# Attention scores of two heads in the two 64-row halves of TensorE, in steps of two PSUM banks

## The diff under test

The two heads of a pair now lie in rows 0 to 63 and 64 to 127, 48 rows of stacked parts each (the product of the two low parts is gone), with two rows for the maxima behind them. The stacks of all 8 pairs are held at once instead of 4, and are loaded by six transfers for a pair instead of two. Four heads (a quad) take five steps, and a step fills two banks, one for each head of the pair; each side has just these two banks. The products of the two heads are issued one right after the other, then one mask product for each bank, over one or two diagonal blocks. One instruction of ScalarE takes the exponential of both banks, and one reduction of VectorE takes both heads. A slot now has a step of one side: even slots the exponentials', odd slots the maxima's, 8 steps ahead. The other work of the turn is laid out anew over the 40 slots, GpSimd's work is spread over slots, and the residual is loaded into another buffer.

```diff
-    SR = 96
-    SLOTS = 4
+    HALF = 64
+    SR = 3 * HD
     PTS = 20
-    UNITS = 5
+    QSTEPS = 5
+    STEPS = NQUAD * QSTEPS
+    LEAD = 8
+    TURN = 2 * STEPS
...
-        banks = [psum(f"bank{i}") for i in range(8)]
+        mx = ctx.enter_context(nc.psum_tensor("mx", [P, 2, T], F32))
+        st = ctx.enter_context(nc.psum_tensor("st", [P, 2, T], F32))
+        banks = [psum(f"bank{i}") for i in range(4)] + [mx[:, 0, :], mx[:, 1, :], st[:, 0, :], st[:, 1, :]]
...
-            qS, kS = sb("qS", [P, SLOTS, 2, T], F32R), sb("kS", [P, SLOTS, 2, T], F32R)
+            qS, kS = sb("qS", [P, NPAIR, T], F32R), sb("kS", [P, NPAIR, T], F32R)
...
-            MT = 1
-            FRONT = {"zt": [1, 1], "in": [3, 5, 7, 9, 11, 12, 13, 14], "ht": [0, 0], "gate": [19],
-                     "qk": [2, 4, 6, 8], "v": [26, 27, 28, 29], "qt": [15, 16, 17, 18], "out": [22, 24]}
-            ODD = {"pv-": [0], "ot-": [3], "t-": [7, 9], "wo-": [12, 17], "pv": [14, 25, 34], "ot": [22, 28, 37],
-                   "mt": [UNITS * p + MT for p in range(NPAIR)]}
-            SILU, Y, STATS_OUT, X1, HZ, STATS, NORM = 17, 20, 27, 29, 35, 36, 39
-            GUESS, NEWTON, SCALE = 10, (11, 11), 12
+            FRONT = {"zt": [4, 4], "in": [7, 8, 9, 10, 11, 12, 13, 14], "ht": [0, 0], "gate": [20],
+                     "qk": [2, 3, 5, 6], "v": [28, 29, 30, 31], "qt": [11, 12, 15, 15], "out": [24, 26]}
+            ODD = {"pv-": [1], "ot-": [6], "t-": [8, 10], "wo-": [12, 17], "pv": [13, 22, 32], "ot": [16, 26, 36],
+                   "mt": [5, 15, 25, 35]}
+            SILU, Y, STATS_OUT, X1, HZ, STATS, NORM = 18, 22, 28, 30, 37, 38, 3
+            GUESS, NEWTON, SCALE = 8, (8, 9), 9
+            PLACE_V, MAKE_U, PRODUCTS, SCALE_OUT, LOAD_X, SCALES_X1, STORE_X1, SCALES_X = 2, (5, 6, 7, 8, 9, 10), 19, 29, 33, 34, 36, 39
...
-            def units(descending):
+            def steps(descending):
...
                 w = (lambda i: (i + 1) * P) if descending else (lambda j: (NT - j) * P)
                 full, three, two, one = (3, 2, 1, 0) if descending else (0, 1, 2, 3)
                 res = []
-                for h in range(2):
-                    res.append([(h, full, 0, w(full))])
-                    res.append([(h, three, 0, w(three)), (h, one, w(three), w(one))])
-                res.append([(0, two, 0, w(two)), (1, two, w(two), w(two))])
+                for e in range(2):
+                    res.append([(e, full, 0, w(full))])
+                    res.append([(e, three, 0, w(three)), (e, one, w(three), w(one))])
+                res.insert(2, [(0, two, 0, w(two)), (1, two, w(two), w(two))])
                 return res
...
+            def diagonals(ap, n, descending):
+
+                blocks = ap.rearrange("p (n x) -> p n x", x=P)
+                if n in (0, 3):
+                    return blocks[:, 3:4, :] if descending else blocks[:, 0:1, :]
+                if n in (1, 4):
+                    return blocks[:, 2:4, :] if descending else blocks[:, 0::3, :]
+                return blocks[:, 1::2, :] if descending else blocks[:, 0::2, :]
...
-                        sp.dma_start(qS[0:4 * HD, s, :, :].bitcast(F32), q.to_broadcast([2 * HD, 2, 2 * T])).then_inc(stacked[s], 16)
-                        sp.dma_start(kS[0:4 * HD, s, :, :].bitcast(F32), k.to_broadcast([2, 2 * HD, 2 * T])).then_inc(stacked[s], 16)
...
+                        for h in range(2):
+                            top = h * HALF
+                            q = q_dram[one(b), pair, h].rearrange("b l d t -> b (l d) t")
+                            kh, kl = (k_dram[one(b), pair, h, part] for part in range(2))
+                            sp.dma_start(qS[top:top + HALF, pair, :].bitcast(F32), q.to_broadcast([2, 2 * HD, T])).then_inc(stacked[pair], 16)
+                            sp.dma_start(kS[top:top + 2 * HD, pair, :].bitcast(F32), kh.to_broadcast([2, HD, T])).then_inc(stacked[pair], 16)
+                            sp.dma_start(kS[top + 2 * HD:top + SR, pair, :].bitcast(F32), kl.rearrange("b d t -> (b d) t")).then_inc(stacked[pair], 16)
...
-                    def exps(b, pair, n):
-                        k = pair * UNITS + n
-                        act.wait_ge(st_full, b * PU + k + 1)
-                        activation(pt[:, k % PTS, :], st_bank[k % 2][:], ACT.Exp).then_inc(exp_done, 1)
+                    def exps(b, k):
+                        act.wait_ge(st_full, b * STEPS + k + 1)
+                        activation(pt[:, pt_slot(k):pt_slot(k) + 2, :], st[:], ACT.Exp).then_inc(exp_done, 1)
...
+                    def maxima(b, k):
+                        dve.wait_ge(mx_full, b * STEPS + k + 1)
+                        quad, n = k // QSTEPS, k % QSTEPS
+                        m = mxs[:, quad % 2, :].rearrange("p (h e i) -> p h e i", h=2, e=2)
+                        if n == 2:
+                            last = nc.vector.tensor_reduce(m[:, :, :, 1], mx[:].rearrange("p h (e c) -> p h e c", e=2), AX.X, ALU.max)
                         else:
-                            for h, i, c, w in MAX_UNITS[n]:
-                                last = nc.vector.tensor_reduce(m[:, h * 4 + i:h * 4 + i + 1], t[:, c:c + w], AX.X, ALU.max)
+                            for e, i, c, w in MAX_STEPS[n]:
+                                last = nc.vector.tensor_reduce(m[:, :, e, i], mx[:, :, c:c + w], AX.X, ALU.max)
                         last.then_inc(mx_read, 1)
...
+                    def scores_for_max(b, k):
+                        quad, n = k // QSTEPS, k % QSTEPS
+                        if n in (0, 2):
+                            pe.wait_ge(stacked[2 * quad + n // 2], b * 96 + 96)
+                        pe.wait_ge(mx_read, b * STEPS + k + 1)
+                        for e, i, c, w in MAX_STEPS[n]:
+                            for h in range(2):
+                                rows_h = slice(h * HALF, h * HALF + SR)
+                                mm(mx[:, h, c:c + w], qS[rows_h, 2 * quad + e, i * P:(i + 1) * P], kS[rows_h, 2 * quad + e, 0:w],
+                                   start=c == 0, stop=False)
+                        for h in range(2):
+                            blocks = diagonals(mx[:, h, :], n, True)
+                            last = mm(blocks, ident16[:], mask_q[:].unsqueeze(1).to_broadcast(list(blocks.shape)), start=False, stop=True)
+                        last.then_inc(mx_full, 1)
...
-                        t = mx_bank[k % 2]
-                        for h, i, c, w in MAX_UNITS[n]:
-                            mm(t[:, c:c + w], qS[0:SR, s, h, i * P:(i + 1) * P], kS[0:SR, s, h, 0:w], start=True, stop=False)
-                            last = mm(t[:, c + i * P:c + w], ident16[:], mask_q[:], start=False, stop=True)
-                        last.then_inc(mx_full, 1)
...
-                        pe.wait_ge(exp_done, b * PU + k + 1)
-                        t = st_bank[k % 2]
-                        for h, j, c, w in ST_UNITS[n]:
-                            mm(t[:, c:c + w], kS[0:SR + 2, s, h, j * P:(j + 1) * P], qS[0:SR + 2, s, h, j * P:T], start=True, stop=False)
-                            last = mm(t[:, c:c + P], ident16[:], mask_k[:], start=False, stop=True)
+                        pe.wait_ge(exp_done, b * STEPS + k + 1)
+                        for e, j, c, w in ST_STEPS[n]:
+                            for h in range(2):
+                                rows_h = slice(h * HALF, h * HALF + SR + 2)
+                                mm(st[:, h, c:c + w], kS[rows_h, 2 * quad + e, j * P:(j + 1) * P], qS[rows_h, 2 * quad + e, j * P:T],
+                                          start=c == 0, stop=False)
+                        for h in range(2):
+                            blocks = diagonals(st[:, h, :], n, False)
+                            last = mm(blocks, ident16[:], mask_k[:].unsqueeze(1).to_broadcast(list(blocks.shape)), start=False, stop=True)
                         last.then_inc(st_full, 1)
...
-                        for slot in range(PU):
-                            p, n = slot // UNITS, slot % UNITS
-                            if att is not None:
-                                scores(att, p, n)
-                            if of_pair(att, nxt, p + 2) is not None:
-                                scores_for_max(*of_pair(att, nxt, p + 2), n)
+                        for slot in range(TURN):
+                            if att is not None and slot % 2 == 0:
+                                scores(att, slot // 2)
+                            if to_max(att, nxt, slot) is not None:
+                                scores_for_max(*to_max(att, nxt, slot))
```

More of the change, by code:

```diff
@@ L247, in in_order @@
             def in_order(table):
-                return [f"{name}{i}" for slot in range(NPAIR * UNITS) for name in table for i in due(table, name, slot)]
+                return [f"{name}{i}" for slot in range(TURN) for name in table for i in due(table, name, slot)]
             f_order, o_order = in_order(FRONT), in_order(ODD)
```

(140 more changed lines are left out.)

127 lines of the change are left out of this document (51 added, 76 removed).

## The computation

```python
q = _rms(heads(wq), qn_w)
k = _rms(heads(wk), kn_w)
v = heads(wv)
scores = jnp.einsum('bhqd,bhkd->bhqk', q, k) * HD ** (-0.5)
causal = jnp.tril(jnp.ones((T, T), bool))
scores = jnp.where(causal[None, None], scores, -jnp.inf)
attn = jax.nn.softmax(scores, axis=-1)
ao = jnp.einsum('bhqk,bhkd->bhqd', attn, v).transpose(0, 2, 1, 3).reshape(B, T, C) @ wo.T
```

## Baseline

| what | value |
|---|---|
| time, median of 3 runs | 1619.75 us (1616.82 to 1622.84) |
| the profiled execution | 1624.05 us, its span 1622.4 us |
| TensorE (PE) products busy | 1412.0 us, 87% |
| TensorE weight loads (PEld) busy | 1098.9 us, 68% |
| VectorE (DVE) busy | 814.0 us, 50% |
| ScalarE (ACT) busy | 637.7 us, 39% |
| GpSimd (POOL) busy | 260.0 us, 16% |
| granted TensorE clock, mean | 0.92 of full speed |
| products for the maxima L965 and their masks L966 | 512 and 512 |
| products for the exponentials L981 and their masks L982 | 512 and 512 |
| products of probabilities and values L994 | 1024, in four widths |

### Its profile

The page is one execution under the profiler, slowest core; times in us unless marked ns, Lnnn a source line. Parts: engine busy times, 40 slices in busy tenths (PEclk is TensorE's granted clock), DMA queues, the critical chain, the costliest instruction groups (busy, mean ns, idle before and its releaser), DMA issues. The chain is left out here.

```text
span 1622.4 us, 23129 instructions
## 1 busy us (share of the span) xinstructions
PE 1412.0 (87%) x8000; PEld 1098.9 (68%) x8000; DVE 814.0 (50%) x1974; ACT 637.7 (39%) x1108; POOL 260.0 (16%) x362
## 2 busy tenths in 40 slices
PE   5466989989898898989968639999999999999997
PEld 4244756667566675755645337979797979797986
DVE  5565857678676776766634224242423232323322
ACT  3041554546455463553534235151515151515140
POOL 4252315132241412413000000000000000000000
PEclk9676999999989999898988859999999999999999
DMA  2013122322323223232322051010101010101000
GB/s 80 14 41 103 66 89 83 118 77 81 107 78 109 85 70 105 81 107 68 111 63 84 9 204 37 1 40 1 39 0 39 0 39 0 39 0 39 5 10 13
DMA packets 47517, 94.67 MB, mean 58 GB/s; under 512 B 4304, under 2 KB 26064, under 8 KB 47056
## 3 DMA queue, kind: packets, MB, share of 16 engines
q1 hardware_dynamic: 42832, 80.61, 15.3%
q0 software_dynamic: 3456, 12.58, 2.6%
q10 hardware_dynamic: 1152, 0.52, 0.1%
HBM read 59.63 MB, written 33.55 MB: 57 GB/s over the span
## 5 line engine op out<-in xcount | busy, mean ns | idle before, releaser
L566 ACT ACTIVATE pt<-bank 128x512 f32<-128x512 f32 x320 | 190.3, 597 | 163.8 <-PE bank L982 159.1
L773 DVE TENSOR_REDUCE mxs<-bank 128x1 f32<-128x512 f32 (+2 forms) x384 | 183.2, 507 | 96.3 <-PE bank L966 89.9
L965 PE MATMUL bank<-kS,qS 96*128 96x512 f32 (+3 forms) x512 | 192.0, 419 | 33.4 <-DVE mxs L773 27.4
L981 PE MATMUL bank<-qS,kS 98*128 98x512 f32 (+3 forms) x512 | 183.1, 402 | 38.4 <-DMA qS<-nmT 37.8
L965 PEld LDWEIGHTS bank<-kS,qS 96*128 96x128 f32 x512 | 110.6, 216 | 41.5 <-DVE mxs L773 21.3
L981 PEld LDWEIGHTS bank<-qS,kS 98*128 98x128 f32 x512 | 105.4, 206 | 49.0 <-DMA qS<-nmT 39.0
L1249 ACT ACTIVATE exact<-bank 128x512 f32<-128x512 f32 x80 | 47.9, 599 | 202.6 <-PE bank L1448 199.5
L1347 DVE TENSOR_TENSOR h_l<-exact,h_h 128x512 fp32r<-128x512 f32 x80 | 55.1, 692 | 132.7 <-ACT h_h L1250 132.3
L966 PE MATMUL bank<-mask_q,ident 128*128 128x128 bf16 x512 | 119.0, 242 | 0.0
L982 PE MATMUL bank<-mask_k,ident 128*128 128x128 bf16 x512 | 116.9, 239 | 0.0
L1362 DVE SCALAR_TENSOR_TENSOR xr_sb<-bank,wts,xr_sb 128x192 f32<-128x192 f32 x128 | 47.5, 413 | 129.2 <-PE bank L1462 129.2
(11 more groups left out here) (220 smaller groups left out, 3022.8 us busy)
## 6 DMA issues: line engine op xcount, KB each, us to landing
qS<-q_dram SPq DMA_DIRECT2D x64, 256.0 KB
kS<-k_dram SPq DMA_DIRECT2D x64, 256.0 KB
x_sb<-in_x POOLq DMA_DIRECT2D x8, 512.0 KB, 7.4
x_dram<-u POOLq DMA_DIRECT2D x8, 512.0 KB, 3.5
xr_dram<-xc POOLq DMA_DIRECT2D x8, 512.0 KB, 4.5
q_dram<-zT_h SPq DMA_DIRECT2D x16, 256.0 KB
q_dram<-zT_l SPq DMA_DIRECT2D x16, 256.0 KB
k_dram<-sq SPq DMA_DIRECT2D x16, 256.0 KB, 2.7
```

Source lines behind the costliest of these rows:

```text
L566: activation(pt[:, k % PTS, :], st_bank[k % 2][:], ACT.Exp).then_inc(exp_done, 1)
L773: last = nc.vector.tensor_reduce(m[:, h * 4 + i:h * 4 + i + 1], t[:, c:c + w], AX.X, ALU.max)
L965: mm(t[:, c:c + w], qS[0:SR, s, h, i * P:(i + 1) * P], kS[0:SR, s, h, 0:w], start=True, stop=False)
L981: mm(t[:, c:c + w], kS[0:SR + 2, s, h, j * P:(j + 1) * P], qS[0:SR + 2, s, h, j * P:T], start=True, stop=False)
```

## A guess before measuring

The prediction took TensorE to set the pace while mixer, projections and attention run together: 1620 us, less 72 saved on scores, plus 25 for exponentials in the turns at the end, gave 1573 us, range 1525 to 1645.

## Timing with the edit

The edit cost 0.68% of the run time.

The changed kernel takes 1630.34 us (median of 13 runs, 1621.23 to 1636.01) against 1619.75 us (13 runs, 1611.25 to 1625.84). The ratio is 1.0068, 95% interval 1.0044 to 1.0093: slower by 0.7%, where 1573 us was predicted. The profiled execution took 1636.01 us, its span is 1634.4 us.

A forecast was written before the change was run, and what follows sets the result against it.

The forecast's parts named there:

- Two heads in separate row halves run side by side: Score products: two heads in separate row halves overlap, as value products do, halving some 30 us a batch.
- 15 us a batch at most, 6 taken back for weight loads and for going to and fro: 9 us: Scores: halving saves at most 15 us a batch, less 6 for serial weight loads and half-array/whole-array switches, leaving 9.
- Work taken off TensorE shortens the turn by as much: 9 us x 8 batches = 72 us: Mixer, projections and attention together: TensorE sets the pace, so 9 us a batch over 8 batches saves 72 us.
- Other products mostly cover the waits: Steps with one two-bank buffer a side: other products mostly hide the two-bank exponential, 1.1 us or so.
- 25 us more in the turns at the end: Last turns, little but attention: the two-bank exponential lies between every two of 20 steps, adding some 25 us.
- The rival, halves that don't overlap and waits at each step, 1685 us: Score steps: no overlap, TensorE waits a further 0.4 us at each of 160 steps, 1685 us; slower was given 0.24.

## Review

### Why the prediction was wrong

The forecast was faster by 47 us; the kernel became 0.7% slower. **The main cause: the change took about 9 us of TensorE's work out of each full turn, but its new layout of the slots makes TensorE stand still longer, in two long waits above all, and in and behind such waits TensorE's clock is granted at half. Counted in the trace, waits and clock give back 8.7 us of it; with the waits filled or removed, half of it came back, and what holds the other half was not found.** In five full turns (with all four kinds of work) the mean granted clock fell from 0.94 to 0.86 of full speed and idle time grew from 45 to 63 us, so that a turn takes 101.2 us instead of 100.4. With idle products put into the two long waits the clock rose to 0.93 and a turn fell to 96.9 us. That kernel took 0.9845 of the time of the kernel before; 21.5 us of its gain over the changed kernel lie in the full turns, and 6.3 us in the experts' part, which has another reason (below). The Trainium skill, "TensorE: Matmul & The Clock Gate", Part 1 (the HAM clock gate), says that the throttled state is the default and that activity releases it; the trace agrees, with 2.93 us for eight output products after a wait of 3.5 us, and 1.57 us for the same eight after idle products.

- *Two heads in separate row halves run side by side.* Right. The two products of a pair start 3 ns apart; two of 512 columns with their masks take 0.55 us instead of 0.76, four of 256 columns 0.58 instead of 1.00.
- *15 us a batch at most, 6 taken back for weight loads and for going to and fro: 9 us.* Right in size, though the 6 us were a guess. Start to start, the scores of four heads fell from 4.5 to 3.3 us a side, 9 us a batch. Each entry into the halves costs 0.1 us: 0.33 us from a full-array product to a score step, against 0.23 between full-array products. The Trainium skill, "TensorEngine Tiling (Array Packing)", Key Properties, says that a change of tiling mode drains TensorE; the 0.1 us agrees, but no run shows that it is the drain.
- *Work taken off TensorE shortens the turn by as much: 9 us x 8 batches = 72 us.* This is the step that failed: five full turns got 4.0 us longer. It read all durations at the clock of before and left the other waits of the turn as they were. Instead 12% of the full turns were at half clock before and 28% after, which cost 5.3 us a turn more of TensorE's busy time, and the waits grew by 3.4 us a turn.
- *Other products mostly cover the waits.* Wrong in its object. The one buffer of two banks for each side, which the forecast looked at, costs little: in five full turns TensorE waited 14.3 us for VectorE's reductions of a step (9.2 before) and 1.1 us for exponentials. But the forecast costed no wait of the new slots. The first quad's transposes stand one slot ahead of the second output product, on the same single bank, and VectorE reaches them late: 3.5 us a turn; the gate then waits up to 4.2 us for the SiLU (2.9 before). Moving those transposes two slots back, one number in the table, removed both waits but for one of 3.6 us, and gave a turn of 96.5 us and 0.9907 of the time before.
- *25 us more in the turns at the end.* Wrong: that stretch went from 256.6 to 247.6 us.
- *The rival, halves that don't overlap and waits at each step, 1685 us.* It did not happen; the loss came from the clock and from other waits.

Beside this, the experts' part, which the change doesn't touch, took 669.0 us instead of 659.5 in the profiled executions, 9.5 of the 12 us between the spans. At each of the two returns of its loop TensorE stood 0.8 to 0.9 us without an instruction, the queue of instruction fetches moved 54 packets instead of 38, and the clock fell behind the gaps. With 50 idle products at the start of TensorE's program, which only move its later code, the gaps were gone, the packets 36, the experts 665.8 us and the kernel level with the one before (1.0009, 0.9980 to 1.0039). The Trainium skill, "Runtime: NRT & Kernel Launch", Instruction fetch mechanics, says that a taken branch to code outside the window held forces a fetch; the gaps at the loop's return agree. So part of the 0.7% hangs on where that loop's code came to lie, 3.2 us by the profiles; the other 6 us of the experts have no cause that was shown. That the large gain is missing hangs on waits and clock.

What stays open: with either wait mended, or both, a turn takes 96 to 97 us and not about 91. The transfers of the next batch's stacks end waits of 17 to 20 us in five turns where those transposes are moved; that they hold the turn was not tried. They are a rival worth trying first, because the change made them six for a pair instead of two: SyncE, which issues them, spent 9 us of a full turn on it before and 58 us after, with single issues of up to 5 us, one after another.

### What to carry to other kernels

When work is taken off TensorE, look at what it does with the time: here the waits grew, the granted clock fell with them, and the products that were left ran slower. So cost a change at the clock that its waits leave, not at the one of the trace before, and read a relaid schedule for single buffers whose reader stands late in another engine's queue. A change that makes TensorE's program longer or shorter can also change how a later loop runs, as the gaps at its return showed here, so measure an untouched stage before giving its time to the change.

### What the runs showed of the hardware

- Twelve products that compute nothing, put into a wait, made the eight needed ones after it run in 1.57 instead of 2.93 us; with two such places a turn fell from 101.2 to 96.9 us.
- Two row halves run two products of 512 columns in 0.42 us to the start of the mask behind them, against 0.32 us for one 96-row product to its mask in the kernel before: a gain of 1.5, not 2, and 0.1 us more for each entry. What is lost is a fixed part of each step: 128 columns more cost a pair 0.06 us, as much as a single product.
- 50 products at the very start of the program decided whether a loop 960 us later had gaps of 0.8 to 0.9 us at its two returns and 18 packets more on the queue of instruction fetches; its part took 3.2 us less without them.
